# Last audio tile and a sixth key unit per batch transposed by TensorE; early output, weights and query projections in another order

## What was changed

The last tile's probabilities are no longer transposed by DMA: 24 TensorE matmuls against the identity write them to PSUM, and ScalarE (four) and VectorE (two) evict them. In each batch a sixth unit's keys are turned by TensorE, in slot 0. The first half of the early output (batches 0 to 6) moves from slot 56 to slot 54. Of the four query projections two come before tile 0's scores, one behind them, one in slot 1. Three weight chunks of each output projection are issued inside the attention's last step instead of behind it, and one context piece behind the attention instead of inside it.

```diff
-        SLOT_TURN = {1: 3, 2: 4, 3: 5, 4: 9, 5: 10}
+        SLOT_TURN = {0: 2, 1: 3, 2: 4, 3: 5, 4: 9, 5: 10}
...
-            return (TB + [M])[n % NB]
+            return ([M] + TB)[(n - PRE_UNITS) % NB]
...
-                if s >= 4 and g + 2 < 2 * B + 2:
+                if s >= 4 and g + 2 < 2 * B + 2 and (g % B < B - 1 or s < RT - 1):
...
                     if x == TILES + LAG:
                         token_probs_in(l)
+                        weights(W_O[l] + 4, W_O[l] + 7)
...
             attention(0)
-            weights(W_O[0] + 4, W_O[0] + 8)
+            piece(1, 1, RT - 1 - PIECES, False)
+            weights(W_O[0] + 7, W_O[0] + 8)
...
             attention(1)
+            piece(2, 1, RT - 1 - PIECES, False)
             piece(2, 1, 3, False)
+            weights(W_O[1] + 7, W_O[1] + 8)
             mask_load(0)
...
-            weights(W_O[1] + 4, len(chunks))
+            weights(W_M, len(chunks))
...
-                if y > 0:
+                if 0 < y <= LAST_TILE:
                     turn_audio(y - 1)
...
+            def turn_last(part):
+
+                i = LAST_TILE % 2
+                if part == 0:
+                    pe.wait_ge(as_max, LAST_TILE + 1)
+                    pe.wait_ge(aph_hi, LAST_TILE + 1)
+                else:
+                    pe.wait_ge(aph_lo, LAST_TILE + 1)
+                for c in range(NB):
+                    if part == 1:
+                        pe.wait_ge(lt_free, c + 1)
+                    for k in range(TPB):
+                        j = c * TPB + k
+                        r = width(j)
+                        at = part * TC + j * P
+                        ins = mm(S[c][0:r, k * P:(k + 1) * P], aph[:, i, at:at + r], ident16, True, True)
+                    ins.then_inc(lt_mm, 1)
...
+                if y == LAST_TILE:
+                    pe.wait_ge(lt_free, NB + 1)
+                    pe.wait_ge(lt_low, NB - 1)
                 for i in range(2):
                     for k in range(2):
-                        pe.wait_ge((apth_full, aptl_full)[i][k], 16 * ((y + 2 - k) // 2))
+                        pe.wait_ge((apth_full, aptl_full)[i][k], 16 * ((min(y, LAST_TILE - 1) + 2 - k) // 2))
...
                 for y in range(RT * B + 3):
-                    if y < RT * B:
+                    if 0 < y < RT * B:
                         audio_scores(y)
+                    if y == 1:
+                        audio_query(NW - 1)
...
+                    if y == RT * B - 2:
+                        early_output(0)
                     if y == RT * B:
-                        for m in range(DC):
-                            early_output(m)
+                        early_output(1)
+                        turn_last(0)
+                        turn_last(1)
...
-            banks = PV + TB
-            for w in range(NW):
-                for c in range(DC):
-                    pe.wait_ge(x_ready, 2 * DC + c + 1)
-                    ins = mm(banks[w][:, 0:NQ], wqa[:, c, w, :], xT[:, c, :], c == 0, c == DC - 1)
-                ins.then_inc(aq_mm, 1)
+            audio_query(0)
+            audio_query(1)
+            audio_scores(0)
+            audio_query(2)
             audio_attention()
...
+            def last_turned(n):
+
+                part, c = divmod(n, NB)
+                act.wait_ge(lt_mm, n + 1)
+                r = LAST if c == NB - 1 else P
+                if r == P:
+                    nc.scalar.activation(last_columns(part, c), S[c].rearrange("p (j r) -> p j r", j=TPB), ACT.Copy)\
+                        .then_inc(lt_free, 1)
...
+                    if y == 0:
+                        query_rest(NW - 2)
                     if 0 < y <= RT * B:
                         audio_low(y - 1)
                     if y == RT * B:
+                        for c in range(1, NB):
+                            last_turned(c)
                         add_audio(TB, ew_mm, 0, EARLY)
...
                         audio_scale(y)
+                    if y == 1:
+                        query_rest(NW - 1)
```

More of the change, by code:

```diff
@@ L245, in build @@
         kp_mm = sem("kp_mm")
+        lt_mm = sem("lt_mm")
+        lt_free = sem("lt_free")
+        lt_low = sem("lt_low")
         kp_full = sem("kp_full")
@@ L429, in by_transfer, with query_bank @@
             return [n for n in range(JP * g, JP * (g + 1)) if not by_tensor(n)]
+        def query_bank(w):
+            return (PV + TB[0:1] + PV[0:1])[w]
         def at_slot(table, y):
@@ L459, in unit_in, with last_columns @@
             return bank.rearrange("p (i h d) -> p i h d", i=2, h=H)
+        LAST_TILE = RT * B - 1
+        def last_columns(part, c):
+            j = part * NT + c * TPB
+            return probT[:, j:j + TPB, (RT - 1) * P:RT * P]
         def average_bank(b, w):
@@ L785, in spread_queries @@
                     pool.wait_ge(as_score, RT * (b - 1))
+                else:
+                    pool.wait_ge(aq_lo, NW)
                 rows = qbd[:, b % 2, :, :].rearrange("p s (w n) -> p s w n", w=NW)
@@ L1038, in unit @@
                     pe.wait_ge(m_lo, PRE_UNITS)
-                    pe.wait_ge(aq_lo, NW)
+                if n == PRE_UNITS + 1:
+                    pe.wait_ge(aq_lo, NW - 1)
                 if n >= PRE_UNITS + NB:
@@ L1053, in turn_unit @@
                     pe.wait_ge(ident_ready, 1)
-                    pe.wait_ge(aq_lo, NW)
+                    pe.wait_ge(aq_lo, 2)
                 else:
@@ L1088, in audio_scores, with audio_query @@
                 ins.then_inc(as_score, 1)
+            def audio_query(w):
+                if w == NW - 1:
+                    pe.wait_ge(aq_lo, 1)
+                for c in range(DC):
+                    pe.wait_ge(x_ready, 2 * DC + c + 1)
+                    ins = mm(query_bank(w)[:, 0:NQ], wqa[:, c, w, :], xT[:, c, :], c == 0, c == DC - 1)
+                ins.then_inc(aq_mm, 1)
             def audio_average(b, w):
@@ L1097, in audio_average @@
                     pe.wait_ge(kp_full, TURNS * (B - 1))
+                if n == 0:
+                    pe.wait_ge(aq_lo, NW)
                 if w == 0:
                     pe.wait_ge(m_lo, NT * (b + 1))
+                if y == LAST_TILE:
+                    pe.wait_ge(lt_free, NB + 1)
+                    pe.wait_ge(lt_low, NB - 1)
                 for i in range(2):
                     for k in range(2):
-                        pe.wait_ge((apth_full, aptl_full)[i][k], 16 * ((y + 2 - k) // 2))
+                        pe.wait_ge((apth_full, aptl_full)[i][k], 16 * ((min(y, LAST_TILE - 1) + 2 - k) // 2))
                     for j in range(NT):
@@ L1405, in turned_keys, with query_high @@
                                      ACT.Copy).then_inc(kp_full, 1)
+            def query_high(w):
+                act.wait_ge(aq_mm, w + 1)
+                nc.scalar.activation(qhl[:, w, 0, :], query_bank(w)[:, 0:NQ], ACT.Copy, scale=-KA ** -0.5)\
+                    .then_inc(aq_hi, 1)
             def audio_exponentiate(y):
@@ L1427, in pick_average @@
                                      scale=1.0 / PROB_SCALE, bias=vbias[:, w:w + 1]).then_inc(attn_ready, 1)
+            def last_turned(n):
[5 more added lines that the diff above has]
+                        .then_inc(lt_free, 1)
+                else:
+                    nc.scalar.activation(last_columns(part, c)[:, 0:TPB - 1, :],
+                                         S[c].rearrange("p (j r) -> p j r", j=TPB)[:, 0:TPB - 1, :], ACT.Copy)
+                    nc.scalar.activation(last_columns(part, c)[0:r, TPB - 1, :],
+                                         S[c].rearrange("p (j r) -> p j r", j=TPB)[0:r, TPB - 1, :], ACT.Copy)\
+                        .then_inc(lt_free, 1)
             def mask_row(b, par):
@@ L1448, in audio_attention @@
                         unit_high(n, y)
+                    if y == RT * B:
+                        for n in range(NB + 1):
+                            last_turned(n)
                     if at_slot(SLOT_PICKS, y):
@@ L1452, in audio_attention @@
                         audio_exponentiate(y)
+                    if y == 1:
+                        query_high(NW - 1)
                     for n in slot_units(y)[0:1]:
@@ L1520, in _ @@
             table(ACT.Exp)
[L1521 to L1524, removed]
+            for w in range(NW - 1):
+                query_high(w)
             audio_attention()
@@ L1823, in add_output, with last_turned @@
                                                    ALU.mult, ALU.add).then_inc(x_ready, 1)
+            def last_turned(c):
+                dve.wait_ge(lt_mm, NB + c + 1)
+                bank, o = S[c].rearrange("p (j r) -> p j r", j=TPB), last_columns(1, c)
+                if c < NB - 1:
+                    nc.vector.tensor_copy(o, bank).then_inc(lt_low, 1)
+                else:
+                    nc.vector.tensor_copy(o[:, 0:TPB - 1, :], bank[:, 0:TPB - 1, :])
```

(9 more changed lines are left out.)

## The program it belongs to

```python
a = layer_norm(audio_kv)                       # (8, 1500, 256)
Q = (x @ Wq.T).reshape(8, 56, 16, 16).transpose(0, 2, 1, 3)
K = (a @ Wk.T).reshape(8, 1500, 16, 16).transpose(0, 2, 1, 3)
V = (a @ Wv.T).reshape(8, 1500, 16, 16).transpose(0, 2, 1, 3)
scores = einsum('bhtd,bhsd->bhts', Q, K) * scale
attn = softmax(where(mask, scores, -inf))
out = einsum('bhts,bhsd->bhtd', attn, V)
x = x + tanh(gate) * (out @ Wo.T)
```

## Baseline

| what | value |
|---|---|
| time, median of 3 (lowest to highest) | 1448.81 us (1448.06 to 1450.09) |
| profiled execution, own time | 1447.18 us |
| its span | 1445.4 us |
| PE busy | 1384.9 us (96%) |
| DVE busy | 987.6 us (68%) |
| ACT busy | 855.7 us (59%) |
| busy in 1200 to 1250 us: PE, DVE, ACT | 44.05, 43.88, 43.01 us of 50 |
| busy in 1400 to 1446 us: PE, DVE, ACT | 30.13, 26.35, 22.35 us of 46 |

### One profiled run, no edit

How to read it: one execution, slowest core, us unless ns; L and a number is a source line. 1 busy time by engine, 2 the same in 40 slices (tenths; PEclk the granted TensorE clock), 3 DMA queues, 4 the chain that set the end, 5 groups by cost and what they waited for, 6 DMA issues and landing times.

```text
span 1445.4 us, 29611 instructions
## 1 busy us (share of the span) xinstructions
PE 1384.9 (96%) x11632; PEld 854.1 (59%) x11632; DVE 987.6 (68%) x2031; ACT 855.7 (59%) x1505; POOL 478.2 (33%) x393
## 2 busy tenths in 40 slices
PE   9999999999999999999999999999999999889966
PEld 5466666666666655566666666666554444444434
DVE  6865555555555658877566566565658899889975
ACT  6655545445455447645544544545545799889974
POOL 5545434434334200234533522520002344334300
PEclk9999999999999999999999999999999999999998
DMA  6399988889898820599988989988622799999998
GB/s 214 91 233 195 189 166 185 179 170 180 181 169 179 164 97 30 114 219 192 189 168 181 182 167 179 186 167 153 181 56 61 129 208 207 211 207 209 198 181 149
DMA packets 652934, 242.62 MB, mean 168 GB/s; under 512 B 625548, under 2 KB 627068, under 8 KB 652796
## 3 DMA queue, kind: packets, MB, share of 16 engines
q1 hardware_dynamic: 652796, 240.73, 83.1%
HBM read 85.28 MB, written 0.52 MB: 59 GB/s over the span
## 4 chain that ended last, share of the span: by engine, by line
PE 76%; DVE 10%; DMA 5%; issue 4%; ACT 4%; SPq 2%; ACTq 0%; POOL 0%; DVEq 0%; POOLq 0%
PE SC L828 41%; PE PV L828 34%; DMA core<-qc 3%; DVE qc L1707 3%; DVE prob L1689 3%; DVE core L1748 2%; ACT qc L1420 1%; DMA core<-core 1%; ACT core L1395 1%; DMA core<-in_wv_dram 1%; ACT rowbuf L1438 0%; DVE core L1740 0%; SPq L597 0%; ACT prob L1411 0%; SPq L599 0%
## 5 line engine op out<-in xcount | busy, mean ns | idle before, releaser
L828 PE MATMUL PV<-core 128*128 128x256 f16 (+1 forms) x7104 | 492.6, 238 | 24.8 <-ACT small L1426 11.8
L828 PEld LDWEIGHTS PV<-core 128*128 128x128 f16 (+1 forms) x7104 | 414.5, 96 | 91.8 <-ACT small L1426 14.8
L1340 ACT ACTIVATE prob<-SC,core 128x500 f32<-128x500 f32 x336 | 223.8, 675 | 409.4 <-DVE core L1713 408.7
L828 PE MATMUL SC<-ctxT,qc 128*128 128x500 f16 x2016 | 443.4, 374 | 0.0
L1682 DVE TENSOR_REDUCE mx<-SC 128x1 f32<-128x500 f32 x330 | 220.9, 669 | 313.1 <-PE SC L828 313.1
L828 PEld LDWEIGHTS SC<-ctxT,qc 128*128 128x128 f16 x2016 | 196.0, 97 | 206.8
L756 POOL CAST ctxT<-stage 128x750 f16<-128x750 f32 x64 | 67.4, 1053 | 428.1 <-PE SC L828 224.2
L1740 DVE SCALAR_TENSOR_TENSOR core<-prob,core 128x1500 f16<-128x1500 f32 x112 | 201.3, 1797 | 6.4 <-ACT core L1349 6.3
L1349 ACT ACTIVATE core<-prob 128x1500 f16<-128x1500 f32 x112 | 162.7, 1453 | 3.5
L828 PE MATMUL SC<-ctxT 128*128 128x512 f16 x552 | 134.8, 383 | 4.4 <-DVE core L1748 4.3
L828 PE MATMUL SC<-qc 128*128 128x512 f16 x480 | 118.9, 394 | 19.6 <-DVE mx L1689 17.1
(11 more groups left out here) (151 smaller groups left out, 1352.1 us busy)
## 6 DMA issues: line engine op xcount, KB each, us to landing
stage<-in_ctx_nat_dram SPq DMA_DIRECT2D x64, 384.0 KB, 3.9
stage<-in_ctx_t_dram SPq DMA_DIRECT2D x64, 375.0 KB, 3.4
stage<-in_ctx_p_dram SPq DMA_DIRECT2D x32, 384.0 KB, 4.1
core<-in_wq_dram SPq DMA_DIRECT2D x8, 512.0 KB, 3.5
core<-in_wk_dram SPq DMA_DIRECT2D x8, 512.0 KB, 3.5
core<-in_wv_dram SPq DMA_DIRECT2D x8, 512.0 KB, 5.0
core<-in_wo_dram SPq DMA_DIRECT2D x8, 512.0 KB, 5.0
core<-core SPq DMA_TRANSPOSE x224, 4.0
```

The costliest lines, as they stand in the source:

```text
L828: return nc.tensor.matmul(o, a, c, start=start, stop=stop, skip_group_check=skip)
L1340: nc.scalar.activation(prob[:, i, c * CW:c * CW + w], SETS[i][c][:, 0:w], ACT.Exp, bias=nmax[:, i, :], accum_out=sum3[:, i, c:c + 1]).then ...
```

## Forecast, written ahead of the run

The prediction took full DMA engines, the chain of waits, and VectorE and ScalarE lines as limits lying close together in the audio stage. Sum: 1448.8 - 1.5 - 1.8 - 2 - 0.5 = 1443.0 us, range 1438.5 to 1448.0.

## Measured

The edit saved 0.51% of the run time.

The kernel after took 1440.81 us (median of 4, 1439.02 to 1443.09) beside 1448.43 us before: ratio 0.9949, 95% interval 0.9933 to 0.9966. Timed a second time it took 1441.93 us (median of 7), ratio 0.9962, interval 0.9945 to 0.9980. The profiled execution after took 1443.09 us, the slowest of its four, with a span of 1441.4 us. The two spans thus differ by 4.0 us only, and the stages have to be compared one by one.

The account below looks back on a forecast made before the run.

Parts of the forecast that it names:

- Middle: Inside the audio stage: the sixth unit takes transposed columns off the full DMA engines; 2 us gained of a possible 4.
- The rival: Audio tiles: ScalarE, not DMA, paces them; seven evictions add 4.1 us, earlier start lost, 1452 us; slower by over 0.2%: 0.10.
- End: Last audio tile: its low half turned by TensorE, last 96 matmuls end near 1437.7 instead of 1439.5; 1.8 us gained.
- Start: First audio tiles: two query windows first, tile 0's minimum about 2.8 us earlier, other spreads partly hidden; 1.5 us kept.
- Weights: Output projections of both attention layers: weights issued earlier gain about 0.5 us for both layers, called uncertain.

## Review

### Why the prediction was right in its total, and where it missed

The forecast was 1443.0 us, 5.8 us below before, from four terms: 1.5 for the audio stage's start (query projections in another order), 1.8 for its end (last tile turned by TensorE), 2 for its middle (sixth unit turned by TensorE), 0.5 for weights issued earlier. Measured were 1440.81 and, in a second timing, 1441.93 us against 1448.43 and 1448.22. Ten traces, with each part in some kernels and not in others, give 5.6 us. That the total came out so near is in part luck: the start gave 2.3 us less than forecast, the weights gave 1.2 and the middle 0.9 more, and at the end a third of the 1.8 us came from TensorE's clock, which the forecast didn't have.

**Main cause.** Three stretches became shorter and one longer. The largest piece is the sixth unit: turning its keys by TensorE instead of by DMA shortened tiles 3 to 55 from 286.3 to 283.3 us (means of five traces each, no overlap: the longest with it took 284.08, the shortest without it 285.02). Turning the last tile by TensorE shortened the end by 1.8 us, 1.2 us of it on the way that the change acts on. Issuing three weight chunks earlier, and one context piece later, shortened the two output projections by 0.30 and 1.42 us; in the second, the longer piece, TensorE no longer waited for a load of weights. The query projections in their new order made the first tiles 0.8 us longer, together with the sixth unit (0.6 to 0.75 us of it are theirs).

**Middle, forecast 2 us, found 2.9.** The direction followed from DMA engines that had 111.4% of their time taken. The rival said that ScalarE paces the tiles, and seven more evictions of 0.58 us would cost 4.1 us. No such cost shows. The likely reason is that ScalarE had idle time left by the DMAs: before it writes a high half it waits until an earlier one has been transposed, and these waits were 3.1, 7.1, 5.7, 2.1 and 7.2 us in five traces without the sixth unit and 1.2, 2.9, 1.1, 3.0 and 1.7 us in five with it. That mechanism is argued and not shown: no run gave the DMA engines less work without giving ScalarE more, the two sets of waits overlap (2.1 us without it, 2.9 and 3.0 with it), and the trace with 2.1 us of them was the slowest of the ten (288.08 us).

**End, forecast 1.8 us, found 1.8, of which 1.2 by the forecast's own path.** The last tile's low half, ready on VectorE, was to reach the matmuls without the transpose that was used at 1438.74, and the last averages were to end 1.8 us earlier. Counted from that half, the final output projection right behind these averages began 1.2 us earlier (means of six traces against four). The other 0.6 us came in that projection itself: it ran at half clock, 3.66 us, in all four traces without the part, and faster, 1.99 to 2.69 us, in three of the six with it. Whether the change brings the clock back there or chance does is open. In one more point the path was another than forecast: it was said that the transpose of the tile before would be the limit then. In the trace after, the averages of both windows start at 1432.08, right behind the turning, with one gap of 0.62 us. Two other things held the gain on this path down. One is a gap in the issue of these 192 matmuls: it was 0.62 us here and 1.41, 0.84, 0, 1.61 and 0.90 us in the other five traces with the part, and without it the way from the low half to the final projection would have been 3.85 to 4.20 us in all six. What causes the gap is open. The other is TensorE's clock. The windows view of the kernel after (us, busy time of PE, PEld, DVE, ACT, POOL, granted clock, DMA share, GB/s):

```profile
1426.00:1430.00 4.00, 2.00 (x16) 1.09 (x14) 2.34 (x4) 3.01 (x5) 0.00 (x0) 0.99 1.01 197
1430.00:1434.00 4.00, 3.15 (x135) 2.81 (x135) 2.87 (x6) 2.10 (x6) 0.00 (x0) 0.50 0.21 40
1434.00:1438.00 4.00, 3.54 (x81) 3.47 (x82) 0.17 (x1) 0.31 (x1) 0.00 (x0) 0.50 0.30 104
```

TensorE was busy for 2.00 of 4 us up to 1430, and then turned the low half and did both averages at half clock (0.50, the 1.2 GHz level). The 12 matmuls that turn a half took 0.83 us for the high and 1.46 us for the low one. In the kernel before the clock was 0.85 from 1434 to 1438 and 0.50 only behind that. With the last tile's turning put alone into the kernel before, the low half took 1.46 us as well, but from 1434 to 1438 and from 1438 to 1442 the clock was 0.64 and 0.79, and the end took 17.20 us instead of 17.95.

**Start, forecast a gain of 1.5 us, found a loss of 0.6 to 0.8.** This step failed. Tile 0's minimum did start 2.7 us earlier, counted from the end of the MLP (6.18 instead of 8.92 us), near the 2.8 us forecast, and the third spread did fit into VectorE's wait for the first exponential. The prediction carried this start on and subtracted only one spread of VectorE. It left out that TensorE paces tile 1 then: it had one more projection, two units and tile 1's scores to do, and VectorE waited 1.85 us for it, so that 1.9 us of the gain were gone there. The fourth projection's spread then took 1.64 us on VectorE ahead of tile 2, the spacing of which grew from 5.16 to 6.77 us. Before, that spread ran while TensorE wrote tile 0's scores, so most of it was hidden (timeline of the kernel before):

```profile
1123.69 1.46 PE L828 MATMUL SC<-qc 128*128 128x512 f16 x6
...
1124.47 0.62 DVE L1916 SCALAR_TENSOR_TENSOR qc<-SC,qc 128x448 f16<-128x448 f32 x1
...
1125.12 0.73 DVE L1921 TENSOR_SCALAR qc<-qc,hm 128x112 f16<-128x112 f16 x4
```

With the reordered queries alone the kernel was timed at 0.9993 (0.9981 to 1.0004) of the kernel before.

**Weights, forecast 0.5 us, found 1.7.** The term had no row behind it. It missed that in the second layer the chain of waits ran through the load of the value weights, 7.34 us, issued behind four other loads in the same queue; that load is on the chain in all five traces with the old order and in none with the new one. With this order alone the kernel was timed at 0.9977 (0.9964 to 0.9990) of the kernel before, 3.0 us less by the means; the traces carry 1.7 us of that, and the rest can be scatter, as the interval reaches down to 1.4 us.

### What to carry to other kernels

Follow an earlier start to the tile where the spacing is the old one again: an early start of 2.7 us was a loss of 0.8 us by tile 3, since the work that was put off came back in slots with no slack. Read the order of issues in the sync queue as you read an engine's: a load that was issued behind four others held the chain for 7.34 us, and issued ahead of them it was off the chain, which was worth 1.42 us. And where DMA engines are full and the compute engines wait a little for them all over, moving a 49th of the transposed columns to TensorE was worth more (2.9 us) than the evictions it added (4.1 us of ScalarE time) cost.

### What the runs showed of the hardware

TensorE's granted clock falls for short stretches of the audio stage, in every trace, and only in part at the same places. In the kernel before five such stretches lie between tiles 3 and 55, and each follows an idle time of TensorE: 3.28, 2.27, 2.21, 3.46 and 2.28 us. The first of them was a wait for a transpose, the others are put down to VectorE, ScalarE or the issue (timeline, TensorE; the last bracket is the idle time before the row):

```profile
1237.47 0.54 PE L828 MATMUL PV<-core 128*32 128x56 f16 x48 [3.28 <-DMA core<-qc]
```

and its windows (columns as above):

```profile
1238.00:1242.00 4.00, 4.00 (x15) 1.49 (x13) 3.01 (x7) 3.00 (x3) 0.00 (x0) 0.61 1.34 174
1242.00:1246.00 4.00, 4.00 (x19) 1.80 (x18) 3.46 (x4) 2.30 (x5) 0.00 (x0) 0.97 0.89 186
```

The clock was 0.61 of full in the 4 us behind an idle time of 3.28 us. The Trainium skill, "TensorE: Matmul & The Clock Gate", section "HAM oscillation — how this bites in real kernels", describes a kernel whose waits for DMAs drop TensorE to half rate again and again; the trace agrees. In this stretch TensorE first waited for a transpose and then worked at a lower clock; the other four stretches follow other waits alike.

These stretches go with about half of the scatter. Runs of the kernel before spread from 1444.61 to 1452.36 us on one chip and from 1442.31 to 1453.87 us on another. Over 85 executions (the kernel before on the first of them, the first timing of the whole and the four single parts, each kernel counted from its own mean) a line fitted to time against mean granted clock falls by 0.94 us (plus or minus 0.22) for each 0.001 of clock and takes up 49% of the variance; the whole change took 1443.09, 1441.19, 1440.42 and 1439.02 us at 0.989, 0.991, 0.992 and 0.993. Even stages that no part touches moved: the MLP with its layer norm took 45.28 us in eight traces and 46.97 us in two, and in both of these the clock fell in the layer norm's first matmuls. For the trace with the weights' order alone:

```profile
1069.00 3.17 PE L832 MATMUL SC<-xT,dmean 128*128 128x448 f32 x4 [0.22 <-DVE xT L1826]
```

The granted clock was 0.65 from 1068 to 1072. In the kernel after it was full there, and the same four matmuls took 1.77 us. Parts worth 1 to 2 us could therefore be sized by the stages of ten traces, but not by one pair of traces, and by the total time only one of four stood clear of the noise.
